# A pass over a tile in which VectorE picks the next tile's keys before it adds this tile's output, and TensorE makes the next similarities before this tile's output matmul

## The chip, the core and the metric

The kernel runs on one core of a Trainium2 chip. The metric is the device time of one execution in microseconds (us). A core has five engines with an instruction stream each: TensorE (PE in the rows; PEld is its weight load), VectorE (DVE), ScalarE (ACT), GpSimd (POOL) and SyncE (SP, which here only issues DMAs). Each works its stream off in order, and a semaphore wait in a stream holds everything behind it in that stream.

## What is computed

2048 rows of 256 numbers (2 batches of 1024) go through four layers, each added to the rows through a tanh gate: an attention on a context of 154 rows, a feed-forward layer with product keys, a second attention whose scores are tanh sums, and a mixture of 8 experts. The change lies in the pass that does the first two layers and feeds the third. Its feed-forward layer is, cut to what matters:

```python
x = x + tanh(g) * ffn(layernorm(x))          # the second layer
q = einsum('btd,ed->bte', hidden, W_q)       # queries
sim = einsum('pbthn,hkpn->pbthk', q, keys)   # similarities with 64 keys, two sides, 4 heads
scores_xy, idx_xy = top_k(sim, 8)            # the picked keys of either side
scores, pk = top_k(sx[..., :, None] + sy[..., None, :], 8)   # the 8 best of 64 pairs: experts
w = silu(einsum('btd,bthkd->bthk', hidden, down_embed[indices]) * softmax(scores))
out = silu(hidden @ W_up.T) @ W_down.T + einsum('bthk,bthkd->btd', w, up_embed[indices])
```

The third layer takes `layernorm(x)` after that, times a matrix W (the features), and forms tanh(feature + text row) for 154 text rows in each batch.

## The kernel before, in words

The 2048 rows are 16 tiles of 128. One pass of the loop, called `front(i)` in every engine's stream, ends tile i and brings on the tiles behind it: it does the expert part of the feed-forward layer of tile i, the attention of tile j = i + 1 with the queries and similarities of j's feed-forward layer, and the first steps of the attention of tile l = i + 2. There is no scheduler: the order of the work on each engine is the order in which the functions stand in that engine's `front`, and semaphores join the engines.

The names that the prediction uses, with their lines:

- `ffn_xn_t` (L867, VectorE) copies the turned, normalised rows of tile j out of PSUM. TensorE's `ffn_pq` (L1443) needs them and makes the queries; VectorE's `ffn_pq` (L888) copies these out (ScalarE does it at L577 in tiles 0 to 3); TensorE's `ffn_sims` (L1456) makes the similarities from that copy.
- `ffn_best(j)` (L897 to L915, VectorE) takes the similarities, and finds the best keys and pairs. `ffn_limits(j)` (L919 to L928) and `ffn_rows(j)` (L934 to L940) work out which experts they name. None of the three needs anything else of TensorE.
- `ffn_out(i, 0)` and `ffn_out(i, 1)` (L1483, TensorE) are the two halves of tile i's output matmul. `ffn_add(i)` (L1001, VectorE) adds the output to the rows, `last_norm(i)` (L871 to L873) takes their mean and variance, GpSimd takes the root (L492), `last_xn(i)` (L878 to L880) normalises, TensorE's `last_turn` (L1436) turns, `last_xn_t(i)` (L884) copies, TensorE's `ffn_feat(i)` (L1491) makes the features, and VectorE's `ffn_feat(i, u)` (L1007) stores them.
- `att_q(l)` (L1365 on TensorE, L803 on VectorE) makes the queries of the attention of tile l; `att_scores(l)` (L1376, TensorE) its scores, which VectorE's `att_shift` (L810) reads first of all in the next pass.

From tile 4 on, a pass also carries one round of the third layer: 78 tanh of 128x512 on ScalarE (L585) into a ring of 13 slots, each consumed by one small matmul (L1505) into the PSUM bank `pr`. The stretches `rows(a, b)` in TensorE's `front` say where those matmuls stand. Slots come free only as TensorE works off these stretches. VectorE's `rho_round` (L1013), the last step of a pass, copies the bank `pr` out, and waits for all 78 matmuls of the round:

```python
dve.wait_ge(h_used, (n + 1) * ROUND + RING)
```

The features of four tiles make a unit u of 512 columns, and a unit's four rounds run in the passes of the four tiles behind it (unit 0 from tile 4, unit 1 from tile 8, unit 2 from tile 12, unit 3 after the loop). At each such start ScalarE waits for the last feature store of the unit: `act.wait_ge(feat_done, (u + 1) * NTU)`. After the loop come the rest of the third layer and the experts, which the change doesn't touch.

Of the kernel before, what the change touches and what calls it, by code (L numbers as in the profile page):

```python
# [48 lines left out]
def build(nc, t, out):  # L49

    ctx = ExitStack()
    with ctx:
# [620 lines left out]
        def _(dve):  # L673
# [108 lines left out]
            def row_of(i):  # L782
                return x[:, i, :] if isinstance(i, int) else x[:, bass.ds(i, 1), :].rearrange("p i d -> p (i d)")
# [16 lines left out]
            def att_q(i):  # L800
                dve.wait_ge(q_made, i + 1)
                for c in range(DC):
                    v = nc.vector.tensor_scalar(q_t[:, c, :], pa[:, 1, c * P:(c + 1) * P], bq[:, c:c + 1], None, ALU.add)  # L803
                v.then_inc(q_ready, 1)
# [70 lines left out]
            def last_xn(i):  # L875
                dve.wait_ge(n_rstd_ready, i + 1)
                at = slice(i, i + 1) if isinstance(i, int) else bass.ds(i, 1)
                nc.vector.tensor_copy(mean3[:, at], n_stat[:, 0:1])  # L878
                nc.vector.tensor_copy(rstd3[:, at], n_rstd)
                nc.vector.tensor_scalar(n_xn, row_of(i), n_stat[:, 0:1], n_rstd, ALU.subtract, ALU.mult).then_inc(n_xn_ready, 1)  # L880
# [5 lines left out]
            def ffn_pq(i):  # L886
                dve.wait_ge(pq_made, i + 1)
                nc.vector.tensor_copy(pq_t, pf[:, 1, :]).then_inc(pq_ready, 1)  # L888
# [6 lines left out]
            def ffn_best(i):  # L895
                dve.wait_ge(sims_made, i + 1)
                nc.vector.tensor_copy(scores, pf[:, 1, :]).then_inc(sims_read, 1)  # L897
                dve.wait_ge(sims_read, i + 1)
                nc.vector.memset(carrier, 0.0)
                for r in range(2 * PH):  # L900
                    v = nc.vector.max(top_xy[:, 8 * r:8 * r + 8], scores[:, NK * r:NK * r + NK])
                ffn_link(i, 1, v, plain=True)
                for h in range(PH):
                    nc.vector.max_index(idx_u[:, 8 * h:8 * h + 8], top_xy[:, 8 * h:8 * h + 8], scores[:, NK * h:NK * h + NK])
                g4 = grid.rearrange("p (h i j) -> p h i j", h=PH, i=8)
                ffn_link(i, 2, nc.vector.tensor_tensor(g4, tx.unsqueeze(3).broadcast_to([P, PH, 8, 8]),
                                                       ty.unsqueeze(2).broadcast_to([P, PH, 8, 8]), ALU.add), plain=True)
                for h in range(PH):
                    v = nc.vector.max(top_s[:, 8 * h:8 * h + 8], grid[:, 64 * h:64 * h + 64])
                ffn_link(i, 3, v)  # L910

                ts = top_s.rearrange("p (h k) -> p h k", h=PH)
                for at, src, best in ((0, sc[:, 0:PH, 0:NX], tx), (16, sc[:, PH:2 * PH, :], ty), (80, ts, ts), (88, tx, tx), (96, ty, ty)):
                    w = src.shape[2]
                    v = nc.vector.tensor_tensor(e_in[:, :, at:at + w], src, best[:, :, 0:1].broadcast_to([P, PH, w]), ALU.subtract)  # L915
                v.then_inc(e_in_ready, 1)
# [81 lines left out]
            def ffn_add(i):  # L998
                xi = row_of(i)
                dve.wait_ge(ffn_made, i + 1)  # L1000
                norm_link(i, 1, nc.vector.scalar_tensor_tensor(xi, pf[:, 2, 0:D], gate[:, 6:7], xi, ALU.mult, ALU.add), plain=True)  # L1001
# [25 lines left out]
            def front(i, u, one=True, two=True, copies=True):  # L1027

                j, l = i + 1, i + 2
                if one:
                    att_shift(j, 0)
                ffn_picked(i)
                ffn_up(i)
                ffn_columns(i)
                if one:
                    att_shift(j, 1)
                ffn_gated(i)
                if one and copies:  # L1040
                    att_prob_t(j, 0)
                    att_prob_t(j, 1)
                ffn_weigh(i, 0)
                if one and copies:
                    att_prob_t(j, 2)
                ffn_weigh(i, 1)
                if one and copies:
                    att_prob_t(j, 3)
                ffn_silu(i, 2)
                if one and copies:  # L1050
                    att_prob_t(j, 4)
                ffn_silu(i, 0)
                if one and copies:
                    att_o(j)
                ffn_silu(i, 1)
                if one:
                    att_scale(j)
                ffn_sum(i, 0)
                if one:
                    att_att_t(j)  # L1060
                ffn_sum(i, 1)
                if one:
                    att_add(j)
                    ffn_norm(j)
                if two:
                    att_norm(l)
                if copies:
                    ffn_w_t(i, 0)
                if one:
                    ffn_xn(j)  # L1070
                if two:
                    att_xn(l)
                if copies:
                    ffn_w_t(i, 1)
                if one:
                    ffn_xn_t(j)
                if two:
                    att_xn_t(l)
                if one and copies:
                    ffn_pq(j)  # L1080
                ffn_add(i)
                last_norm(i)
                if two:
                    att_q(l)
                last_xn(i)
                if one:
                    ffn_best(j)
                last_xn_t(i)
                if one:
                    ffn_limits(j)  # L1090
                ffn_feat(i, u)
                if one:
                    ffn_rows(j)

            attention(0)
            take_mask(1)
# [10 lines left out]
            with dve.Fori(0, NTU) as i:  # L1107
                front(i, 0, copies=False)
# [218 lines left out]
        def _(pe):  # L1327
# [152 lines left out]
            def ffn_out(i, k):  # L1480
                pe.wait_ge(w_t_ready, i * 2 + k + 1)
                for e in range(4 * k, 4 * k + 4):
                    v = mm(pf[:, 2, 0:D], big2[:, e * P:(e + 1) * P], ue[:, e, :], start=False, stop=e == NE // P - 1)  # L1483
                if k == 1:
                    v.then_inc(ffn_made, 1)
# [39 lines left out]
            def front(i, b1, b2, tanh=None):  # L1525

                rows = (lambda k0, k1: tanh_rows(*tanh, k0, k1)) if tanh else (lambda k0, k1: None)
                one, two = b1 is not None, b2 is not None  # L1530
                j, l = i + 1, i + 2
                ffn_up(i)
                rows(0, 8)
                if one:
                    att_scores(j, b1, 1)
                rows(8, 16)
                ffn_g(i)
                rows(16, 20)
                ffn_down(i)
                rows(20, 28)  # L1540
                if one:
                    att_prob(j, 0)
                    att_prob(j, 1)
                if one:
                    att_prob(j, 2)
                    att_pv(j, b1, 0)
                rows(28, 32)
                if one:
                    att_prob(j, 3)
                    att_pv(j, b1, 1)  # L1550
                rows(32, 36)
                if one:
                    att_prob(j, 4)
                    att_pv(j, b1, 2)
                    att_pv(j, b1, 3)
                rows(36, 44)
                if one:
                    att_o(j)
                rows(44, 48)
                if one:  # L1560
                    att_out(j)
                rows(48, 52)
                if one:
                    att_wo(j)
                rows(52, 56)
                ffn_w(i, 0)
                rows(56, 60)
                ffn_w(i, 1)
                if one:
                    ffn_turn(j)  # L1570
                if two:
                    att_turn(l)
                ffn_out(i, 0)
                if one:
                    ffn_pq(j)
                ffn_out(i, 1)
                rows(60, 64)
                if two:
                    att_q(l)
                if one:  # L1580
                    ffn_sims(j)
                rows(64, 68)
                last_turn(i)
                if two:
                    att_scores(l, b2, 0)
                rows(68, 72)
                ffn_feat(i)
                rows(72, ROUND)
# [167 lines left out]
```

## Time and profile before

| | us |
|---|---|
| three runs | 1692.26, 1689.97, 1692.47 (median 1692.26) |
| the profiled execution: its own time | 1692.24 |
| its span, first to last instruction | 1690.4 |
| busy in the span: TensorE / VectorE / ScalarE | 1250.0 / 1056.6 / 1013.9 |

Read it by stages, since these shares are means over stages with different limits: tiles 0 to 3 take until about 331 us, tiles 4 to 15 until about 1095, the remaining tanh rounds until about 1290, the experts until about 1640, and the gathering of their rows the rest. The change acts in the first two only. There one pass takes about 62 us (tiles 0 to 3) or 65 us (tiles 4 to 14).

### The profile page before, as it was taken

Reading aid. Unit: us, or ns where it says so; the run is one execution under the profiler, and the core shown is the slowest. Engines: PE = TensorE matmul, PEld = TensorE weight load, DVE = VectorE, ACT = ScalarE, POOL = GpSimd, SP = SyncE. Lnnn points to the kernel's source line nnn. Section 1 sums busy time; section 2 is a strip of 40 time slices with the busy share of each in tenths; the row PEclk is TensorE's granted clock in tenths of the full one; section 3 lists DMA queues with packets and bytes.
Section 4 is the critical chain, followed back from the end, with each engine's and each line's share of the span. In section 5 each row is a group of like instructions: output and inputs, shape, how many; then the busy total and the mean of one; then the engine's idle time right before and its main releaser. Section 6 shows DMA issues by size and latency. Waiting matters only on the chain.

```text
span 1690.4 us, 26596 instructions
## 1 busy us (share of the span) xinstructions
PE 1250.0 (74%) x8534; PEld 762.5 (45%) x8535; DVE 1056.6 (63%) x2334; ACT 1013.9 (60%) x1728; POOL 97.0 (6%) x128
## 2 busy tenths in 40 slices
PE   4567566678878878778878887766764299999970
PEld 2345445434434434334434444211110289999960
DVE  3588789789898898898898898644512411111103
ACT  0122122397897897988988989999995033332320
POOL 0000000000000000000000000002210200000015
PEclk9768768799999989999999999877776599999995
DMA  6920000000000000000000000050001245555524
GB/s 205 363 92 0 0 0 0 1 1 3 2 1 3 1 11 3 0 2 2 0 11 3 0 3 3 1 208 27 28 28 35 81 165 177 183 186 185 176 99 133
DMA packets 51029, 102.29 MB, mean 61 GB/s; under 512 B 6552, under 2 KB 39832, under 8 KB 44312
## 3 DMA queue, kind: packets, MB, share of 16 engines
q1 hardware_dynamic: 47896, 93.13, 15.9%
q0 software_dynamic: 3072, 8.39, 1.6%
q8 instruction: 33, 0.54, 0.1%
q14 instruction: 28, 0.23, 0.0%
HBM read 71.78 MB, written 29.62 MB: 60 GB/s over the span
## 4 chain that ended last, share of the span: by engine, by line
PE 29%; ACT 26%; issue 22%; DVE 16%; POOL 3%; ACTq 2%; DMA 2%; SPq 1%; DVEq 0%; POOLq 0%
ACT arena L585 23%; PE pa L1669 8%; PE pf L1682 8%; PE pr L1505 3%; PE pf L1483 2%; DVE arena L949 2%; DVE arena L944 2%; ACT arena L555 2%; POOL arena L525 2%; DVE arena L810 1%; PE pf L1443 1%; PE pf L1463 1%; DVE arena L813 1%; PE pf L1468 1%; ACTq L585 1%
## 5 line engine op out<-in xcount | busy, mean ns | idle before, releaser
L585 ACT ACTIVATE arena<-arena 128x512 f32<-128x512 f32 x1248 | 775.3, 708 | 55.3 <-PE pr L1505 36.3
L1505 PE MATMUL pr<-arena 128*32 128x512 f32 x2496 | 376.1, 674 | 146.0 <-ACT arena L585 145.8
L661 ACT ACTIVATE arena<-pa,arena 128x128 f32<-128x128 f32 x312 | 89.2, 368 | 208.2 <-PE pa L1669 208.2
L1505 PEld LDWEIGHTS pr<-arena 128*32 128x32 f32 x2496 | 59.1, 113 | 329.4 <-ACT arena L585 285.3
L1669 PEld LDWEIGHTS pa<-arena 128*128 128x128 f32 x1248 | 146.8, 193 | 3.8 <-DVE arena L1292 0.9
L1669 PE MATMUL pa<-arena 128*128 128x128 f32 x1248 | 147.4, 276 | 1.1 <-DVE arena L1292 1.1
L1682 PE MATMUL pf<-arena 128*128 x624 | 143.5, 382 | 0.8 <-issue 0.8
L536 ACT ACTIVATE arena<-arena 128x1232 f32<-128x1232 f32 x32 | 39.4, 1230 | 164.2 <-DVE arena L813 164.2
L1682 PEld LDWEIGHTS pf<-arena 128*128 128x128 f32 x624 | 116.3, 191 | 16.7 <-issue 1.0
L1301 DVE TENSOR_TENSOR arena<-pf,arena 128x256 f32<-128x256 f32 x39 | 16.6, 425 | 133.6 <-PE pf L1682 133.6
L1292 DVE COPY arena<-pf 128x256 f32<-128x256 f32 x39 | 16.6, 425 | 133.4 <-PE pf L1660 133.4
L1463 PE MATMUL pf<-arena 128*128 128x512 f32 x128 | 80.7, 788 | 15.0 <-DVE arena L893 15.0
L982 DVE SCALAR_TENSOR_TENSOR arena<-arena 128x2048 f32<-128x2048 f32 x32 | 72.8, 2287 | 2.2 <-ACT arena L555 1.8
L971 DVE TENSOR_TENSOR arena<-arena,pf 128x2048 f32<-128x2048 f32 x32 | 72.5, 2280 | 0.0
L957 DVE TENSOR_TENSOR arena<-arena 128x4096 f32<-128x4096 f32 x16 | 70.8, 4426 | 0.6
L949 DVE TENSOR_TENSOR arena<-arena 128x4096 f32<-128x4096 f32 x16 | 70.7, 4419 | 0.0
L944 DVE TENSOR_TENSOR arena<-arena 128x4096 f32<-128x4096 f32 x16 | 70.6, 4415 | 0.0
L1450 PEld LDWEIGHTS pf<-arena 128*128 128x128 f32 x512 | 63.9, 206 | 9.3 <-issue 9.2
L1450 PE MATMUL pf<-arena 128*128 128x128 f32 x512 | 65.9, 291 | 0.0
L1483 PE MATMUL pf<-arena 128*128 128x256 f32 x256 | 65.8, 403 | 0.0
L1463 PEld LDWEIGHTS pf<-arena 128*128 128x128 f32 x128 | 31.4, 259 | 67.7 <-issue 41.1
L555 ACT ACTIVATE arena<-arena 128x2048 f32<-128x2048 f32 x32 | 59.6, 1899 | 2.0 <-DVE arena L971 1.9
(254 smaller groups left out, 1700.1 us busy)
## 6 DMA issues: line engine op xcount, KB each, us to landing
arena<-in_w SPq DMA_DIRECT2D x47, 1024.0 KB, 4.9
rows_d<-arena SPq DMA_DIRECT2D x1, 16512.0 KB, 55.3
arena<-rows_d SPq DMA_DIRECT2D x39, 128.0 KB, 4.0
outs_d<-arena SPq DMA_DIRECT2D x39, 128.0 KB, 1.8
arena<-in_x SPq DMA_DIRECT2D x2, 1024.0 KB, 10.7
out<-arena SPq DMA_DIRECT2D x4, 512.0 KB, 3.6
rho_d<-arena SPq DMA_DIRECT2D x64, 20.0 KB
arena<-rho_d SPq DMA_DIRECT2D x4, 320.0 KB, 3.3
```

Of the source, the lines that this page charges most:

```text
L555: nc.scalar.activation(big2[:, h], big1[:, h], ACT.Tanh, scale=0.5).then_inc(u_tanh, 1)
L585: nc.scalar.activation(ring[:, k % RING, :], feat_t[:, u, c, :], ACT.Tanh, bias=col).then_inc(h_ready, 1)
L661: v = nc.scalar.activation(hid_t[par][:, n], hid_acc[par][:, n], ACT.Gelu_apprx_tanh, bias=bias_up[:, bass.ds(e * FC + f, 1)])
L944: ffn_link(i, 12, nc.vector.tensor_tensor(b4, sc[:, PH:2 * PH, :].unsqueeze(2).broadcast_to([P, PH, NX, NK]), t16_.unsqueeze(3).broadcast_ ...
L949: nc.vector.tensor_tensor(b4, b4, e_in[:, :, 16:80].unsqueeze(2).broadcast_to([P, PH, NX, NK]), ALU.mult)
L982: v = nc.vector.scalar_tensor_tensor(big1[:, h], big2[:, h], 1.0, big1[:, h], ALU.add, ALU.mult)
L1450: v = mm(pf_flat[:, f * P:(f + 1) * P], w_up[:, k, f * P:(f + 1) * P], f_xn_t[:, k, :], start=k == 0, stop=k == 1)
L1463: v = mm(pf[:, n, :], f_xn_t[:, k, :], de[:, k, n * 512:(n + 1) * 512], start=k == 0, stop=k == 1)
L1483: v = mm(pf[:, 2, 0:D], big2[:, e * P:(e + 1) * P], ue[:, e, :], start=False, stop=e == NE // P - 1)
L1505: v = mm(pr[32 * j:32 * j + 32, :], window[:, c, 31 - r:63 - r], ring[:, kk % RING, :], start=r == 0 and c == 0, stop=last)
L1669: v = mm(hid_acc[par][:, f * P:(f + 1) * P], w1[par][:, k * FF + f * P:k * FF + (f + 1) * P], row_t[:, k * P:(k + 1) * P], start=k == 0, s ...
L1682: v = mm(y_acc[par], hid_t[par][:, f * P:(f + 1) * P], w2[:, bass.ds((e * FC + f) * D, D)], start=f == 0, stop=f == FC - 1)
```

## The change

Two `front` functions are written in another order; no instruction is added, dropped or altered. On VectorE `ffn_best(j)` goes ahead of `ffn_add(i)`, `ffn_limits(j)` ahead of `last_xn(i)`, and `ffn_rows(j)` ahead of `last_xn_t(i)`. On TensorE `ffn_pq(j)`, the rows 60 to 64 and `ffn_sims(j)` go ahead of both halves of `ffn_out(i)`, and `att_q(l)` goes behind them.

```diff
 (VectorE, front)
                 if one and copies:
                     ffn_pq(j)
+                if one:
+                    ffn_best(j)
                 ffn_add(i)
                 last_norm(i)
                 if two:
                     att_q(l)
+                if one:
+                    ffn_limits(j)
                 last_xn(i)
                 if one:
-                    ffn_best(j)
+                    ffn_rows(j)
                 last_xn_t(i)
-                if one:
-                    ffn_limits(j)
                 ffn_feat(i, u)
-                if one:
-                    ffn_rows(j)
 (TensorE, front)
+                if one:
+                    ffn_pq(j)
+                rows(60, 64)
+                if one:
+                    ffn_sims(j)
                 ffn_out(i, 0)
-                if one:
-                    ffn_pq(j)
                 ffn_out(i, 1)
-                rows(60, 64)
                 if two:
                     att_q(l)
-                if one:
-                    ffn_sims(j)
                 rows(64, 68)
                 last_turn(i)
```

TensorE in a pass of tiles 4 to 13, from the turned rows of tile j (L1430) and of tile l (L1358) on; L1505 are rows of the tanh round, - is before and + is now:

```order
 L1430 MATMUL pf<-arena 128x128 x2
 L1358 MATMUL pa<-arena 128x128 x2
-L1483 MATMUL pf<-arena 128x256 x4
-L1443 MATMUL pf<-arena 128x128 x8
-L1483 MATMUL pf<-arena 128x256 x4
-L1505 MATMUL pr<-arena 32x512 x4
-L1365 MATMUL pa<-arena 128x128 x4
-L1456 MATMUL pf<-arena 128x128 x4
+L1443 MATMUL pf<-arena 128x128 x8
+L1505 MATMUL pr<-arena 32x512 x4
+L1456 MATMUL pf<-arena 128x128 x4
+L1483 MATMUL pf<-arena 128x256 x8
```

The queries and similarities (L1443, L1456) now stand ahead of the output matmul (L1483). Between the two stands one group of rows instead of half an output matmul, a group of rows and the attention's queries.

VectorE at the end of the same pass before, from the copy of the turned rows (L884) to the first step of the next pass (L810):

```order
L884 COPY arena<-pf 128x256
L919 CAST arena<-arena 128x32
L921 MATCH_REPLACE arena<-arena 128x64 x4
...
L928 TENSOR_TENSOR arena<-arena 128x256
L1007 COPY arena<-pf 128x2x128
L934 TENSOR_REDUCE arena<-arena 128x32
...
L940 TENSOR_REDUCE arena<-arena 128x64
L1013 COPY arena<-pr 128x512
...
L810 TENSOR_REDUCE arena<-pa 128x8
```

Work of tile j stood between the copy L884 and the store L1007 (L919 to L928), and between that store and the round's copy L1013 (L934 to L940). The same place now:

```order
L880 TENSOR_SCALAR arena<-arena 128x256
L934 TENSOR_REDUCE arena<-arena 128x32
...
L940 TENSOR_REDUCE arena<-arena 128x64
L884 COPY arena<-pf 128x256
L1007 COPY arena<-pf 128x2x128
L1013 COPY arena<-pr 128x512
...
L810 TENSOR_REDUCE arena<-pa 128x8
```

L884, L1007 and L1013 now follow each other with nothing between them.

## Rows read from the trace of the kernel before

**Rows 1.** Busy time of the engines in one pass (tile 9 into 10); columns as named.

```profile
core 0: us, PE busy (x) PEld busy (x) DVE busy (x) ACT busy (x) POOL busy (x), PEclk, DMA share, GB/s
705.88:770.81 64.93, 52.90 (x403) 27.31 (x402) 58.12 (x116) 55.94 (x86) 1.65 (x3) 0.97 0.01 1
```

**Rows 2.** Timeline of VectorE, end of a pass: start us, us, engine, line, idle before.

```profile
704.36 0.42 DVE L867 COPY arena<-pf 128x256 f32<-128x256 f32 x1
...
707.71 0.69 DVE L888 COPY arena<-pf 128x512 f32<-128x512 f32 x1 [2.60 <-PE pf L1443]
709.57 0.48 DVE L1001 SCALAR_TENSOR_TENSOR arena<-pf,arena 128x256 f32 x1 [1.17 <-PE pf L1483]
...
711.53 0.61 DVE L803 TENSOR_SCALAR arena<-pa,arena 128x128 f32<-128x128 f32 x2 [0.60 <-PE pa L1365]
...
712.49 0.69 DVE L897 COPY arena<-pf 128x512 f32<-128x512 f32 x1
...
717.03 0.42 DVE L884 COPY arena<-pf 128x256 f32<-128x256 f32 x1
...
719.80 0.42 DVE L1007 COPY arena<-pf 128x256 f32 x1 [0.16 <-DVE arena L928]
720.14 0.41 DVE L934 TENSOR_REDUCE arena<-arena 128x32 f32<-128x256 f32 x1
...
723.31 0.69 DVE L1013 COPY arena<-pr 128x512 f32<-128x512 f32 x1 [0.25 <-DVE arena L940]
723.92 1.43 DVE L810 TENSOR_REDUCE arena<-pa 128x8 f32<-128x1232 f32 x1
```

**Rows 3.** Timeline of TensorE in the same stretch; x counts two records for one matmul.

```profile
705.72 1.95 PE L1443 MATMUL pf<-arena 128*128 128x128 f32 x16
707.50 1.90 PE L1483 MATMUL pf<-arena 128*128 128x256 f32 x8
...
710.33 1.16 PE L1365 MATMUL pa<-arena 128*128 128x128 f32 x8
711.32 1.06 PE L1456 MATMUL pf<-arena 128*128 128x128 f32 x8
...
713.31 0.44 PE L1436 MATMUL pf<-arena 128*128 128x128 f32 x2
...
715.04 1.06 PE L1505 MATMUL pr<-arena 128*32 128x512 f32 x8
717.50 1.16 PE L1491 MATMUL pf<-arena 128*128 128x128 f32 x8 [1.40 <-DVE arena L884]
718.59 1.92 PE L1505 MATMUL pr<-arena 128*32 128x512 f32 x12
```

**Rows 4.** Timeline of TensorE behind two long gaps.

```profile
600.84 1.94 PE L1505 MATMUL pr<-arena 128*32 128x512 f32 x8 [3.41 <-ACT arena L585]
...
1041.96 1.16 PE L1491 MATMUL pf<-arena 128*128 128x128 f32 x8 [3.07 <-DVE arena L884]
```

**Rows 5.** TensorE in two stretches behind such a gap: us, busy, granted clock, DMA.

```profile
341.04:347.06 6.02, 6.02 (x17) 0.75 0.00 0
600.84:608.36 7.52, 7.52 (x16) 0.60 0.00 0
```

**Rows 6.** Timelines of ScalarE and VectorE at the starts of units 1 and 0.

```profile
588.41 6.23 ACT L585 ACTIVATE arena<-arena 128x512 f32<-128x512 f32 x10 [6.25 <-DVE arena L1007]
...
599.67 1.22 DVE L893 SCALAR_TENSOR_TENSOR arena<-arena,pf 128x1024 f32<-128x1024 f32 x1 [0.80 <-ACT arena L540]
...
339.87 1.22 DVE L893 SCALAR_TENSOR_TENSOR arena<-arena,pf 128x1024 f32<-128x1024 f32 x1 [1.10 <-ACT arena L540]
```

**Rows 7.** Timeline of ScalarE where tile 14 passes into tile 15.

```profile
1044.99 1.95 ACT L585 ACTIVATE arena<-arena 128x512 f32<-128x512 f32 x3 [2.02 <-PE pr L1505]
```

**Rows 8.** Timelines of TensorE, ScalarE and VectorE at the end of tile 2's pass.

```profile
248.84 3.38 PE L1483 MATMUL pf<-arena 128*128 128x256 f32 x8
...
254.04 0.59 ACT L577 COPY arena<-pf 128x512 f32<-128x512 f32 x1 [6.43 <-PE pf L1443]
...
255.89 0.48 DVE L1001 SCALAR_TENSOR_TENSOR arena<-pf,arena 128x256 f32 x1 [6.38 <-PE pf L1483]
```

More of the change, by code:

```diff
@@ L1572, in front @@
                     att_turn(l)
-                ffn_out(i, 0)
                 if one:
                     ffn_pq(j)
+                rows(60, 64)
+                if one:
+                    ffn_sims(j)
+                ffn_out(i, 0)
                 ffn_out(i, 1)
-                rows(60, 64)
                 if two:
                     att_q(l)
-                if one:
-                    ffn_sims(j)
                 rows(64, 68)
```

## The prediction

> **What bounds the kernel now.** I read the busy time by stretches first. In a pass of tiles 4 to 14 VectorE is busy 58.12 of 64.93 us, ScalarE 55.94, TensorE 52.90 [rows 1]. None is full, so the order of waits decides, and VectorE, with the least room, is the one to follow. Second I read its timeline through the stretch that the change rewrites [rows 2]. Its waits for others lie here: 2.60 us for the queries (L888), 1.17 for the output matmul (L1001), 0.60 for the attention's queries (L803), 0.16 and 0.25 for itself. From the copy L867 (ends 704.78) to the first step of the next pass (L810, 723.92) pass 19.14 us. Whatever the change adds to or takes from that stretch is added to or taken from the pass, because the rest of a pass starts from L810. Third, TensorE's timeline [rows 3] shows what these waits are for. L1443 stood behind half an output matmul and started at 705.72, though its rows were there at 704.78. Near the end, L1491 waits 1.40 us for the copy L884 and runs 1.16 us, and six rows run behind it until 720.51. Before the change VectorE noticed neither: limits stood behind L884 and rows behind L1007.
>
> **The change, in a pass of tiles 4 to 13**, on the clock of rows 2 and 3. Nothing is added or dropped and no DMA moves, so only waits change.
>
> - Queries: L1443 starts at 704.8 instead of 705.72, so L888 starts 0.92 earlier, at 706.79.
> - Similarities: they need that copy (0.69 us), then 1.06 us (L1456) and some 0.08 for the two hand-overs (L1491 starts 0.05 after L884 ends). The rows 60 to 64 run during the copy. L897 starts at 706.79 + 1.83 = 708.62, and VectorE stands idle for about 1.2 us: a new wait that eats the 1.17 saved at L1001.
> - `ffn_best` takes 4.54 (712.49 to 717.03), so the add stands at 713.16. The output matmul takes two times 1.90 from 708.6 and is done by then. Add and norm take 1.36 (709.57 to 711.53 less the wait of 0.60), the attention's query copies and `last_xn` together 0.96 (711.53 to 712.49), limits 2.27 (717.03 to 719.64, less 0.34 for the copy), rows 2.92 (720.14 to 723.06). GpSimd's root is hidden behind limits. L884 then starts at 720.67 and ends at 721.09.
> - Now the end. L1491 starts 0.05 later and takes 1.16; VectorE waits for it some 1.25 us, since limits no longer stand there. The six rows start 1.09 behind L1491 (717.50, 718.59), run 1.92 and end at 724.16. The round's copy L1013 needs them, so VectorE waits again, some 1.4 us after its 0.42 us store, and L810 follows 0.61 later, at 724.8. That is 0.89 us later than 723.92. Ten passes: **+8.9 us**.
>
> **TensorE's gap.** `last_turn` (L1436) waits for `last_xn`, which is ready at 717.8, when before L1436 ran at 713.31. TensorE has worked off similarities, output, attention queries and one group of rows by 714.2 (708.6, two times 1.83, 0.99, 1.07). So it idles for about 3.6 us in each pass, with L1376, rows 68 to 72, the features and the last rows queued behind. The trace of before has no such gap at this place in these tiles; the nearest rows are others. After 3.41 us of waiting the four rows took 1.94 us instead of 1.06 [rows 3, 4], and the granted clock was 0.60 over 7.52 us: 3.0 us lost. After a like gap at 341 it was 0.75 over 6.02 us: 1.5 us lost [rows 5]; the levels are 0.5 and 1.0, 1.2 and 2.4 GHz. After 3.07 us the clock held, 1.16 us for L1491 [rows 4]: nothing lost. From L1436 to the end of rows 68 to 72 TensorE has 2.79 us of work (713.31 to 716.10), done at 720.64 at full clock, 0.5 ahead of L884's end. So the loss is 0, or 1.0, or 2.5 us in a pass. Nearest to 3.6 is the gap of 3.41; I take the smaller of its losses, 1.0, for tiles 4 to 14: **+11.0**, between 0 and 27.5. The Trainium skill ("TensorE: Matmul & The Clock Gate", HAM oscillation) speaks against this change: a loop that leaves TensorE idle for long between bursts has its clock throttled again in every pass. By that rule the loss stands in all eleven passes; rows 4 show one long gap without it.
>
> **Unit starts.** ScalarE starts a unit when L1007 is stored [rows 6], works twelve tanh and two exponentials, and only then does what L893 waits for; VectorE is already late there, by 1.10 at tile 4 and 0.80 at tile 8. L1007 now stands 2.5 us ahead of L810 (722.3, 724.8) instead of 4.12. So these waits grow by 1.65 at tiles 8 and 12. At tile 4 there is no round to copy, and only the store's 0.34 is left of 3.26: 2.9 more. Together **+6.2**, between 0 (if the tanh were late for another reason) and 7.
>
> **Tiles 14 and 15.** There ScalarE sets the pace, with hardly a wait. It restarts when the last rows come free, 1044.99, after 2.02 us [rows 7]. Those rows now end at 724.16 instead of 720.51 on the clock above: **+3.65**. In tile 15 rows 60 to 64 stand ahead of the output matmul whose features unit 3 waits for: **+1.1** (1.06 for a group), 0 if ScalarE isn't done by then.
>
> **Tiles 0 to 3.** ScalarE copies the queries here and TensorE begins at half clock: half an output matmul took 3.38 us instead of 1.90 [rows 3, 8]. L1443 can start at 248.84. At 3.5 us (1.95 at full, 3.9 at half clock), with ScalarE's 0.59 and 1.06 for the similarities, `ffn_best` starts at 254.1 and the add at 258.65, which is 2.76 later than 255.89. What follows the add took 12.73 (1.36, 0.96, 4.54, 2.61, 3.26) and takes 9.4 to 10.35, with the wait for L1491 at full or half clock. That is between -0.6 and +0.4 in a pass; I take **0**. If the clock stayed low through similarities and output, the add would come 3.8 later: +15 over four tiles.
>
> **Sum.** 8.9 + 11.0 + 6.2 + 3.65 + 1.1 + 0 = 30.9. The profiled execution's own time is 1692.24 (span 1690.4), the median of the runs 1692.26. 1692.2 + 30.9 = **1723 us**.
>
> **Rivals.**
>
> 1. The clock holds through the new gap, as behind 3.07 us [rows 4]. Then the sum is 19.9: 1712. For it: TensorE works without a pause for nine microseconds ahead of the gap. Against: 3.6 is longer than either gap shown.
> 2. The clock falls harder, 2.5 in a pass, or tiles 0 to 3 stay at the low clock: 16 us more, 1739.
> 3. Faster: the two new waits at the end cost less than I read. All that the change removes (0.92 + 1.17 + 0.60 + 0.16 + 0.25 = 3.1) less the wait for the similarities, 1.2, is 1.9 us a pass. So below 1.9 us for the waits ahead of L1007 and L1013 together the change gains; with both gone it is 11 times 1.9 and 2.4 in tiles 0 to 3: 1669. For it: ends of matmuls are modelled. Against: ScalarE restarts at the modelled end of the last rows (720.51 here; likewise at tile 14), and these waits follow from VectorE's own order.
> 4. ScalarE or TensorE, not VectorE, sets the pace of a pass, and VectorE's order is worth nothing: 1692. Against: ScalarE is idle for 9 of 64.93 us [rows 1].
>
> **Chances.** The forecast 0.45, rival 1 0.25, rival 2 0.12, rival 3 0.12, rival 4 0.06. No change means within 0.2%, 3.4 us, about what a measurement of this kernel can tell. Faster 0.12, same 0.06, slower 0.82. The range that holds 8 in 10 reaches from below rival 1, with 8 us for its terms, to near rival 2: 1704 to 1738.
>
> **What would show it.** Right: in the profile after, L888 waits about 1.7 instead of 2.60; L897 about 1.2; L1001 and L803 nothing; L1007 1.25 or more and L1013 1.4 or more; L1436 stands behind a gap of 3.6 us, and the clock falls behind it; a pass takes 66 to 67 us instead of 64.93. Wrong: L1007 and L1013 without waits, or a pass of 64 us or less; passes of 65.8 with a full clock speak for rival 1.

## The result and the profile after

The changed kernel took 1736.88 us (median of four runs, 1735.38 to 1740.59), the kernel before 1691.77 beside it. The ratio is 1.0272, with a 95% interval from 1.0252 to 1.0291: 45 us slower. The forecast was 1723, with a range of 1704 to 1738, so the result lies just inside its upper end. One run of the kernel before, beside e1 to e4 below, was in a slow state, at 2461.8 us, and counts in no ratio. The profiled execution after has a span of 1733.8 us against 1690.4, 43.4 more.

Where do these 43.4 us arise? L957 is a long VectorE step that stands once in every tile, so its starts mark the passes. From the one in tile 0 to the one in tile 3, before takes 187.8 us and after 187.7. The pass in which unit 0 starts gains 3.0 us. The ten passes of tiles 4 to 13 gain 33.0, tile 14 gains 6.1, tile 15 up to the start of unit 3 2.3, and nothing comes behind that. With −0.7 us at the start and −0.1 in tiles 0 to 3, this adds up to the +43.6 at which unit 3 starts. The ten passes can be read off one row each (timeline of VectorE: start, us, engine, line, operation). First before, tiles 4 and 14:

```profile
349.02 4.43 DVE L957 TENSOR_TENSOR arena<-arena 128x4096 f32<-128x4096 f32 x1
...
1000.74 4.42 DVE L957 TENSOR_TENSOR arena<-arena 128x4096 f32<-128x4096 f32 x1
```

and the same two after:

```profile
351.30 4.42 DVE L957 TENSOR_TENSOR arena<-arena 128x4096 f32<-128x4096 f32 x1
...
1035.97 4.42 DVE L957 TENSOR_TENSOR arena<-arena 128x4096 f32<-128x4096 f32 x1
```

651.7 us have become 684.7. Busy time hardly changed: one pass after, by stretches (columns as in [rows 1]; PEclk is the granted clock), and two pieces at the end of the same pass and just behind it:

```profile
675.50:743.00 67.50, 53.09 (x402) 27.04 (x401) 58.23 (x117) 55.80 (x86) 1.66 (x3) 0.97 0.01 1
...
736.40:741.70 5.30, 5.30 (x33) 1.98 (x32) 2.20 (x4) 2.14 (x4) 0.00 (x0) 0.74 0.00 0
741.70:745.00 3.30, 3.30 (x30) 2.75 (x25) 2.45 (x3) 2.98 (x6) 0.00 (x0) 1.00 0.06 12
```

VectorE is busy 58.23 us instead of 58.12 [rows 1], so nearly all of the 2.57 us by which this pass is longer are waits. VectorE's timeline at its end shows which, and answers [rows 2]:

```profile
723.51 0.69 DVE L888 COPY arena<-pf 128x512 f32<-128x512 f32 x1 [1.81 <-PE pf L1443]
725.59 0.69 DVE L897 COPY arena<-pf 128x512 f32<-128x512 f32 x1 [1.39 <-PE pf L1456]
...
730.13 0.48 DVE L1001 SCALAR_TENSOR_TENSOR arena<-pf,arena 128x256 f32 x1
...
737.82 0.42 DVE L884 COPY arena<-pf 128x256 f32<-128x256 f32 x1
740.64 0.42 DVE L1007 COPY arena<-pf 128x256 f32 x1 [2.39 <-PE pf L1491]
742.51 0.69 DVE L1013 COPY arena<-pr 128x512 f32<-128x512 f32 x1 [1.45 <-PE pr L1505]
743.12 1.43 DVE L810 TENSOR_REDUCE arena<-pa 128x8 f32<-128x1232 f32 x1
```

The wait for the queries (L888) has fallen from 2.60 to 1.81, and L1001 waits no more. A wait for the similarities has come (L897, 1.39), and two at the end: 2.39 for the features (L1007), where 0.16 stood, and 1.45 for the last rows (L1013), where 0.25 stood. L888, L897 and L1013 wait within 0.02 us of these figures in all ten passes. L1007 waits 2.24 to 3.18, and that it varies points at TensorE. Its timeline over the same stretch answers [rows 3]:

```profile
729.84 1.07 PE L1505 MATMUL pr<-arena 128*32 128x512 f32 x8
735.00 0.44 PE L1436 MATMUL pf<-arena 128*128 128x128 f32 x2 [4.09 <-DVE arena L880]
735.37 1.08 PE L1376 MATMUL pa<-arena 32*128 32x308 f32 x8
...
737.52 1.86 PE L1505 MATMUL pr<-arena 128*32 128x512 f32 x8
739.31 1.16 PE L1491 MATMUL pf<-arena 128*128 128x128 f32 x8
```

TensorE stands idle for 4.09 us ahead of `last_turn`. Behind that the same four rows take 1.86 us that took 1.07 just before the gap; the granted clock is 0.74 over 5.30 us. So L1491 starts at 739.31, 1.1 us after the copy it needs has ended (738.24). In other passes the low clock lasts longer, as here:

```profile
802.55 0.69 PE L1436 MATMUL pf<-arena 128*128 128x128 f32 x2 [4.10 <-DVE arena L880]
803.16 1.41 PE L1376 MATMUL pa<-arena 32*128 32x308 f32 x8
```

The gap is the same, but `last_turn` itself already takes 0.69 instead of 0.44. Over 7 us from L1436 on, the granted clock was 0.50 to 0.76 in all eleven passes from tile 4 to 14 after, and 1.00 in all eleven before, where no gap stood at this place.

On the page the loss comes out at ScalarE, in the row of the tanh (busy, mean ns, idle just before them), here of the kernel after:

```profile
L585 ACT ACTIVATE arena<-arena 128x512 f32<-128x512 f32 x1248 | 774.2, 708 | 123.2 <-PE pr L1505 83.9
```

Before, that row had 775.3 us of work and 55.3 us of idle time. The tanh are as long as ever, but ScalarE waits for slots that TensorE frees later. One should not read from it that TensorE is too slow: its waits are for VectorE (L880), whose own are for TensorE (L1491, L1505).

### The profile page after: what moved, and what is told of

Its sections match the earlier page's. It is cut to its first block, busy times and chain, and to the rows that moved or that the text cites. A ratio compares the mean times of both kernels' runs of the same rounds, so it can differ in the third digit from the quotient of the medians.

```text
span 1733.8 us, 26611 instructions
## 1 busy us (share of the span) xinstructions
PE 1264.8 (73%) x8534; PEld 764.2 (44%) x8535; DVE 1058.7 (61%) x2334; ACT 1012.8 (58%) x1728; POOL 97.1 (6%) x128
## 4 chain that ended last, share of the span: by engine, by line
PE 34%; ACT 26%; issue 20%; DVE 13%; POOL 3%; DMA 1%; ACTq 1%; SPq 1%; POOLq 0%; DVEq 0%
ACT arena L585 23%; PE pa L1669 8%; PE pf L1682 8%; PE pr L1505 6%; ACT arena L555 2%; POOL arena L525 2%; PE pf L1463 2%; PE pf L1468 1%; PE pf L1443 1%; PE pf L1450 1%; DVE arena L949 1%; DVE arena L944 1%; PE pf L1491 1%; DVE arena L810 1%; PE pa L1376 1%
## 5 line engine op out<-in xcount | busy, mean ns | idle before, releaser
L1505 PE MATMUL pr<-arena 128*32 128x512 f32 x2496 | 382.9, 684 | 145.2 <-ACT arena L585 145.2
L1505 PEld LDWEIGHTS pr<-arena 128*32 128x32 f32 x2496 | 59.8, 114 | 329.8 <-ACT arena L585 285.7
L1682 PEld LDWEIGHTS pf<-arena 128*128 128x128 f32 x624 | 116.3, 191 | 17.0 <-issue 1.3
L1463 PE MATMUL pf<-arena 128*128 128x512 f32 x128 | 71.1, 705 | 15.3 <-DVE arena L893 15.3
L957 DVE TENSOR_TENSOR arena<-arena 128x4096 f32<-128x4096 f32 x16 | 70.8, 4425 | 0.6
L1450 PEld LDWEIGHTS pf<-arena 128*128 128x128 f32 x512 | 59.3, 194 | 10.1 <-issue 10.0
L1450 PE MATMUL pf<-arena 128*128 128x128 f32 x512 | 61.5, 279 | 0.0
L1483 PE MATMUL pf<-arena 128*128 128x256 f32 x256 | 59.4, 384 | 0.0
L1468 PE MATMUL pf<-arena 128*128 128x256 f32 x256 | 59.3, 383 | 0.0
```

Of the source, the lines that this page charges most:

```text
L1450: v = mm(pf_flat[:, f * P:(f + 1) * P], w_up[:, k, f * P:(f + 1) * P], f_xn_t[:, k, :], start=k == 0, stop=k == 1)
L1463: v = mm(pf[:, n, :], f_xn_t[:, k, :], de[:, k, n * 512:(n + 1) * 512], start=k == 0, stop=k == 1)
L1468: v = mm(pf[:, 2, 0:D], up_t[:, f * P:(f + 1) * P], w_down[:, f, :], start=f == 0, stop=False)
L1505: v = mm(pr[32 * j:32 * j + 32, :], window[:, c, 31 - r:63 - r], ring[:, kk % RING, :], start=r == 0 and c == 0, stop=last)
L1682: v = mm(y_acc[par], hid_t[par][:, f * P:(f + 1) * P], w2[:, bass.ds((e * FC + f) * D, D)], start=f == 0, stop=f == FC - 1)
```

## The experiments

All are variations of the two kernels. "Pass" is the mean of the ten passes of tiles 4 to 13, and "tiles 0–3" that of the first three passes, both from the starts of one VectorE step. The clock is the granted one over 7 us from `last_turn` on, the lowest and highest of the passes of tiles 4 to 13. The kernel before had medians of 1693.8, 1694.7 and 1693.3 beside the experiments; the ratios go by these. e1 to e4 rest on two runs each.

| kernel | us | ratio to before | pass | tiles 0–3 | gap ahead of L1436 | clock behind it |
|---|---|---|---|---|---|---|
| before | 1691.8 | | 65.17 | 62.59 | none | 1.00 |
| after | 1736.9 | 1.0272 [1.0252, 1.0291] | 68.47 | 62.56 | 3.9–4.2 | 0.60–0.76 |
| e1_vector_half | 1790.8 | 1.0573 [1.0526, 1.0620] | 72.20 | 65.9 | 8.3–8.5 | 0.58–0.74 |
| e2_tensor_half | 1738.1 | 1.0262 [1.0191, 1.0333] | 68.21 | 64.2 | 0.8–1.1 | 0.84–1.00 |
| e3_norm_first | 1739.8 | 1.0272 [1.0228, 1.0316] | 68.38 | 62.9 | 1.8–2.0 | 0.76–0.97 |
| e4_gap_filled | 1721.5 | 1.0164 [1.0120, 1.0208] | 66.91 | 62.7 | 1.1–1.4 | 1.00 |
| e5_rows_last | 1715.8 | 1.0122 [1.0103, 1.0140] | 66.35 | 62.9 | 1.8–2.0 | 0.76 or 1.00 |
| e6_rows_split | 1695.4 | 1.0005 [0.9996, 1.0015] | 65.42 | 61.2 | 1.8–2.0 | 0.76 or 1.00 |
| e7_copy_late | 1692.9 | 0.9992 [0.9977, 1.0006] | 65.05 | 61.2 | 1.8–2.0 | 0.76 or 1.00 |
| e8_up_in_gap | 1686.2 | 0.9964 [0.9950, 0.9977] | 64.38 | 61.4 | none | 1.00 |

**Each half alone.** e1 has the new order on VectorE alone, e2 on TensorE alone.

> VectorE's new order alone, TensorE's order as before. Theory (VectorE's order is what is paid, by the waits it lays open): the similarities come as late as before, 12.4 us into the end of the pass, so the picks cannot start earlier than before (wait for the similarities some 4 us), and the add, the root, the turn and the copies stand 7 to 8 us later; the waits at the feature store and at the round's copy stay (2.3 to 3.1 and 1.45). A pass grows from 64.93 to about 70.6 to 71.3, ten of them +60, with unit starts, tiles 0 to 3 and tile 14 some +85: about 1775 us. Rival (TensorE's half is what costs, VectorE's half is free or a gain): a pass of 65 or less, about 1692 us or less.

> TensorE's new order alone, VectorE's order as before. Theory: the output matmul now ends behind queries, rows and similarities, at 712.2 instead of 709.5, so VectorE waits some 4.8 us at the add (1.17 before) and 1.8 at the query copy (2.60 before); no wait at the feature store or the round's copy, and no gap of over 2 us ahead of last_turn. A pass grows by 2.1 to 67.0; tiles 0 to 3 by 1.9 each: about 1692 + 21 + 2 + 1 + 8 = 1724 us. Rival (TensorE's half is the useful one): a pass of 64.9 or less and 1692 us or less.

With VectorE's half alone a pass is 7 us longer. VectorE picks keys first, but TensorE still makes the similarities behind the whole output matmul. Timeline of VectorE and, last, of TensorE in e1:

```profile
758.35 0.69 DVE L888 COPY arena<-pf 128x512 f32<-128x512 f32 x1 [2.60 <-PE pf L1443]
763.07 0.69 DVE L897 COPY arena<-pf 128x512 f32<-128x512 f32 x1 [4.02 <-PE pf L1456]
...
772.49 0.69 PE L1436 MATMUL pf<-arena 128*128 128x128 f32 x2 [8.46 <-DVE arena L880]
```

The similarity wait is 4.02, the gap has grown to 8.46, and the two waits at the end are those of the kernel after (here 3.31 and 1.45). With TensorE's half alone the loss lies at another place, in VectorE's add (timelines of VectorE and TensorE in e2):

```profile
739.64 0.48 DVE L1001 SCALAR_TENSOR_TENSOR arena<-pf,arena 128x256 f32 x1 [4.99 <-PE pf L1483]
...
742.43 0.44 PE L1436 MATMUL pf<-arena 128*128 128x128 f32 x2 [1.07 <-DVE arena L880]
...
747.31 1.16 PE L1491 MATMUL pf<-arena 128*128 128x128 f32 x8 [2.08 <-DVE arena L884]
```

L1001 waits 4.99 instead of 1.17. The waits at L897, L1007 and L1013 are those of before again. In most of these passes the clock falls behind the second gap, some 2.08 us ahead of L1491, and four of these, at 67.7 to 67.8, are no longer than the first pass, where it held (67.7): on VectorE `ffn_limits` stands ahead of the store of the features and covers the delay. Two passes take 69.1, and in both the clock fell earlier, in the middle of the pass, just ahead of a place where VectorE waits for TensorE (L844). TensorE and VectorE in a pass of the first kind, then VectorE in one of the second:

```profile
473.32 1.87 PE L1491 MATMUL pf<-arena 128*128 128x128 f32 x8 [2.07 <-DVE arena L884]
...
475.62 0.42 DVE L1007 COPY arena<-pf 128x256 f32 x1 [0.16 <-DVE arena L928]
...
726.53 0.42 DVE L844 TENSOR_TENSOR arena<-pa,arena 128x256 f32<-128x256 f32 x1 [1.74 <-PE pa L1423]
```

So VectorE's half needs TensorE's (1790.8 us alone, 1736.9 with it), while TensorE's half costs as much alone as with VectorE's (1738.1), by another wait. The waits at the end come from VectorE's half, and a fallen clock costs only where somebody waits for TensorE. Both halves cost more than expected, by 16 and 14 us. Of the 2.75 us that a pass of e2 has more than the usual 64.93, 3.82 − 0.79 − 0.60 = 2.4 are the three waits (L1001, L888, L803). Its first passes are longer by 1.6 us each, since the add waits there too.

**The gap on TensorE: shortened, and filled.** e3 does `last_xn` ahead of `ffn_limits`, so that `last_turn` can start sooner. e4 leaves VectorE as after and has TensorE make three 128x512 matmuls in the gap whose result nobody reads.

```diff
 (e3: VectorE, front)
                 if two:
                     att_q(l)
-                if one:
-                    ffn_limits(j)
                 last_xn(i)
                 if one:
+                    ffn_limits(j)
                     ffn_rows(j)
 (e4: TensorE, front)
                 rows(64, 68)
+                if one:
+                    for k in range(3):
+                        mm(pf[:, 0, :], ident, de[:, 0, 0:512], start=True, stop=True)
                 last_turn(i)
```

> The changed kernel with last_xn ahead of ffn_limits, everything else as changed: last_turn is released 2.3 us earlier, so TensorE's gap of 4.1 us shrinks to 1.8 or less, while VectorE has the same work ahead of its copy and the same two waits behind it. Theory (the gap lowers TensorE's clock, which makes the features late by 1.0 to 1.7 us in a pass): the wait at the feature store falls from 2.3 to 3.1 to about 1.25, the wait at the round's copy stays 1.45, a pass is 66.3 to 66.5, and the whole is 16 to 18 us shorter than the change: about 1720 us. Rival (the features are late for another reason, as the order of TensorE's work): the waits stay, about 1737 us.

> The changed kernel with three needless 128x512 matmuls of the identity (2.7 us, into a bank nobody reads) in TensorE's gap ahead of last_turn; no order is altered. Theory (the clock falls because TensorE idles 4.1 us there): with a gap of 1.4 us left the granted clock stays at full behind it, the wait at the feature store falls to about 1.25, the wait at the round's copy stays 1.45, passes 66.3 to 66.6: about 1720 us. Rival 1 (the clock has nothing to do with it): 1737 us. Rival 2 (the added matmuls come in the way of last_turn): longer than 1737 us.

e3 missed by 20 us, and its row on TensorE says why (its lines are one less than those of the kernel after; timeline):

```profile
740.77 0.44 PE L1435 MATMUL pf<-arena 128*128 128x128 f32 x2 [2.02 <-DVE arena L880]
...
746.40 2.03 PE L1490 MATMUL pf<-arena 128*128 128x128 f32 x8 [2.83 <-DVE arena L884]
748.36 2.65 PE L1504 MATMUL pr<-arena 128*32 128x512 f32 x12
```

The gap ahead of `last_turn` has shrunk from 4.09 to 2.02. What was taken from it stands ahead of the features as a second gap of 2.83, and now the features themselves run slowly, 2.03 instead of 1.16, and the last rows 2.65 instead of 1.92, both with VectorE waiting for them. The gap was moved behind work that nobody was waiting for, to just ahead of work that VectorE does wait for.

e4 came out as expected. Timelines of TensorE (L1585 are the needless matmuls) and VectorE, and a stretch behind `last_turn`:

```profile
727.55 2.84 PE L1585 MATMUL pf<-arena 128*128 128x512 f32 x6
731.71 0.44 PE L1436 MATMUL pf<-arena 128*128 128x128 f32 x2 [1.32 <-DVE arena L880]
...
735.01 1.16 PE L1491 MATMUL pf<-arena 128*128 128x128 f32 x8 [0.50 <-DVE arena L884]
...
736.33 0.42 DVE L1007 COPY arena<-pf 128x256 f32 x1 [1.38 <-PE pf L1491]
...
732.00:739.00 7.00, 6.50 (x51) 3.20 (x50) 4.04 (x8) 3.42 (x6) 0.00 (x0) 1.00 0.00 0
```

Needless work makes the kernel 15.4 us faster (1736.9 to 1721.5). The clock stays at 1.00, L1491 waits for its copy again instead of being late, and L1007 waits 1.38 instead of 2.39. This separates the two costs: of the 45 us some 15 are the clock, and some 28 (1721.5 − 1693.8) are there at full clock. The Trainium skill ("TensorE: Matmul & The Clock Gate", HAM oscillation) describes a loop that is throttled anew in each round because TensorE is left waiting between its bursts, there for a DMA, and advises loops that leave no such wait. Both agree with these runs: the clock is low in all passes with the gap (0.60 to 0.76), high in all ten with the gap filled.

**The waits at the end: work between the copies.** If L1007 and L1013 wait because nothing stands between the three copies, work put back there must take the waits away. e5 is e3 with `ffn_rows` behind the store again, ahead of L1013; on VectorE it differs from the kernel before in `ffn_best` ahead of the add and `ffn_limits` ahead of the copy L884. e6 then cuts `ffn_rows` in two, its first two steps ahead of the feature store and the rest behind it, and puts rows 60 to 64 back behind the output matmul in tile 15. e7 also moves the second copy of the turned expert weights, `ffn_w_t(i, 1)`, behind `ffn_xn_t(j)`, so that TensorE gets the rows for the queries earlier.

```diff
 (VectorE, front, against after; e5 has ffn_rows(j) whole, behind ffn_feat)
                 if copies:
                     ffn_w_t(i, 0)
-                if copies:
-                    ffn_w_t(i, 1)          (e7 only)
 ...
                     ffn_xn_t(j)
+                if copies:
+                    ffn_w_t(i, 1)          (e7 only)
 ...
-                if one:
-                    ffn_limits(j)
                 last_xn(i)
                 if one:
-                    ffn_rows(j)
+                    ffn_limits(j)
                 last_xn_t(i)
+                if one:
+                    ffn_rows(j, 0)         (e6, e7)
                 ffn_feat(i, u)
+                if one:
+                    ffn_rows(j, 1)         (e6, e7)
```

> The changed kernel with VectorE's last steps as before the change (last_xn, limits, last_xn_t, feature store, rows) and only ffn_best ahead of the add; TensorE's order as changed. Theory (what is paid are the waits that the new order lays open behind the copy of the turned rows, and the clock behind TensorE's long gap): rows cover the last tanh rows again, so the wait at the round's copy goes from 1.45 to none; the feature store still waits some 1.3 us, at full clock, since the copy now comes right after the limits and TensorE has no gap above 2 us there. A pass is 65.2 to 65.5 instead of 67.5 to 68.2, tiles 14 and 15 are 3 us longer than before: about 1698 us. Rival (the picks ahead of the add are what costs, wherever the rest stands): a pass stays above 67, about 1735 us.

> As the run before this one, with the rows cut in two: the first two steps (1.1 us) ahead of the feature store, the rest behind it, so that both waits are covered; and in tile 15, where there are no picks, TensorE's order as before. Theory: the feature store waits 0.4 or less, the round's copy not at all; what is left are the waits for queries (1.81) and similarities (1.39). A pass is 64.3, 0.6 below 64.93; the store is 1 us nearer to the next pass, which costs 1 us at each of the three unit starts, and the last rows of tile 14 end 1.5 us later: about 1688 to 1691 us, 0 to 4 us faster than before. Rival (the clock falls elsewhere or ScalarE holds the pace): 1692 us or more.

> As the run before this one, with the second copy of the turned weights (0.61 us) behind the copy of the next tile's turned rows instead of ahead of it, so that it runs while VectorE waits for the queries. Theory (queries, their copy and similarities are now the chain that VectorE waits on): they start some 0.4 us earlier, the wait for the queries falls by 0.6, a pass is 63.9: about 1684 to 1687 us. Rival (TensorE's output matmul, which needs that copy, becomes late and VectorE waits at the add): no gain over the run before, or a loss.

e5, e6 and e7 came out 18, 4 and 6 us above what was expected of them. Each was reckoned at full clock, and in each the clock falls in four of the ten passes. In e5 the wait at L1013 fell from 1.45 to 0.25, where it was before. The best passes take 65.5, but not all do. Two of its passes, timeline of TensorE, have the same gap and go apart:

```profile
660.76 0.44 PE L1436 MATMUL pf<-arena 128*128 128x128 f32 x2 [2.01 <-DVE arena L880]
661.12 1.39 PE L1376 MATMUL pa<-arena 32*128 32x308 f32 x8
...
794.91 0.44 PE L1436 MATMUL pf<-arena 128*128 128x128 f32 x2 [2.02 <-DVE arena L880]
795.28 0.80 PE L1376 MATMUL pa<-arena 32*128 32x308 f32 x8
```

In the first the clock falls right behind a gap of 2.01 us, L1007 then waits 3.02, and the pass is longer by some 2 us; in the second, with 2.02, it holds, and L1007 waits 1.44. e6 gains 20 us over e5, about half of it in the ten passes. The first steps of `ffn_rows` cover most of the wait for the features: the store, L1009 here, waits 0.58 at full clock (timeline of VectorE in e6).

```profile
717.23 0.42 DVE L1009 COPY arena<-pf 128x256 f32 x1 [0.58 <-PE pf L1495]
```

And tiles 0 to 3 become 1.4 us shorter each than before. With that the change costs nothing any more (1.0005), and e7 takes another 0.4 us off a pass at full clock (64.51 to 64.14; L888 waits 1.22), but its time, 0.9992, is still not to be told from no change: the clock falls in four of its ten passes, which are 65 to 67 us long. This is one (timeline of TensorE in e7, where the lines of TensorE are four more, and a stretch):

```profile
714.09 0.69 PE L1440 MATMUL pf<-arena 128*128 128x128 f32 x2 [2.02 <-DVE arena L880]
...
714.09:721.09 7.00, 7.00 (x42) 2.81 (x42) 4.80 (x19) 3.27 (x6) 0.00 (x0) 0.76 0.00 0
```

**Useful work in the gap.** What e4 did with needless matmuls can be done with needed ones. In e8 the first half of the next tile's up matmuls, which stand at the start of the next pass, goes into the gap of e7. The wait that stood ahead of all of them now stands ahead of the second half only, and the first half of tile 0 is done ahead of the loop.

```diff
 (TensorE, front)
-                ffn_up(i)              (start of the pass)
+                ffn_up(i, 1)           (its second half)
 ...
                 rows(64, 68)
+                if one:
+                    ffn_up(j, 0)       (the first half, of the next tile)
                 last_turn(i)
```

> The kernel with the rows split in two and the second weights copy late (1692.9 against 1694.7), and in it the first half of the next tile's up matmuls (L1456 chunks 0 to 3 of ffn_up, four of eight per pass) moved on TensorE from the start of the next pass into the gap of about 2.0 us ahead of last_turn. Theory (the clock loss behind that gap is all that keeps these passes above 64.1 us; useful work in the gap holds the clock as the needless matmuls did): passes of 64.1 us in all of tiles 4 to 13 instead of a mix of 64.1 and 65.2 to 65.9, the granted clock at 1.0 behind the gap, so about 1685 to 1688. Rival (the gap is only moved: up matmuls are missing at the start of the next pass, where TensorE then waits, and the clock falls there, or last_turn stands behind the moved matmuls and the features come later): passes stay at 65 or more in several tiles, 1692 or above. In tiles 0 to 3 both expect no change worth 1 us a pass.

The result is as expected. Eight of its ten passes take 64.13 to 64.16 us or a little less, and the two others are the starts of units 1 and 2 (65.46 and 65.74). Timelines of TensorE and VectorE, and the stretch behind `last_turn` (in e8 L1455 are the up matmuls, L1440 is `last_turn`, L1009 the store of the features, L1015 the round's copy):

```profile
709.23 2.05 PE L1455 MATMUL pf<-arena 128*128 128x128 f32 x16
711.31 0.44 PE L1440 MATMUL pf<-arena 128*128 128x128 f32 x2
...
715.43 0.42 DVE L1009 COPY arena<-pf 128x256 f32 x1 [0.58 <-PE pf L1497]
717.88 0.69 DVE L1015 COPY arena<-pr 128x512 f32<-128x512 f32 x1 [0.25 <-DVE arena L942]
...
711.31:718.31 7.00, 7.00 (x54) 3.68 (x55) 5.96 (x21) 4.42 (x8) 0.00 (x0) 1.00 0.00 0
```

The moved matmuls take the 2 us that TensorE had idle, `last_turn` does not wait behind them, and the clock is 1.00. At 1686.2 us the kernel is faster than before by 0.36% (interval 0.23 to 0.50%; the slowest of its six runs took 1690.2, the fastest of ten of the kernel before beside it 1690.7), and than the changed one by some 50 us. So an order with the picks ahead of the add can pay, though by little, once its waits are covered and its gap is filled. The later copy and the divided up matmuls were not tried in the kernel before, so how much of the gain is the change's own stays open; without either, at full clock, a pass of e6 takes 64.51 against 64.93.

## Why the prediction was right, and where it was not

Its direction and its two main causes held: two waits at the end of a pass in place of those that the change takes away, and a gap on TensorE behind which the clock falls. But the sum of 30.9 was 14 us short of 45.1. In the ten passes of tiles 4 to 13, the term for the pass at full clock (with the unit starts) was some 5 us too small and that for the clock some 4; one pass, that of tile 12, brought 1.4 that the sum doesn't have, and tiles 14 and 15 were 2.6 short.

- **Queries, similarities.** L888 was to wait about 1.7 and L897 about 1.2; they wait 1.81 and 1.39 in the passes of tiles 4 to 13. L1001 and L803 wait no more, as said. From L888 to L897 pass 2.08 us instead of the 1.83 reckoned, because the similarities, at 1.16, and the hand-overs are a little longer than the terms taken.
- **The two waits at the end.** L1007 was to wait 1.25 or more and L1013 1.4 or more. At full clock (e4) they wait 1.25 to 1.38 and 1.45 to 1.47: both as reckoned.
- **The pass without the clock.** Here one term was mis-sized: +0.89 was forecast, and e4's ordinary passes, at 66.52, have +1.59, so passes of 66 to 67 us came at full clock only, and 67.4 to 68.2 after. The missing 0.7 are small sums on the way to L884: 0.13 up to L888, 0.25 up to L897, 0.18 from there to L884 (0.15 of it a wait at L878 for the last step of `ffn_limits`), and 0.1 to 0.2 in the waits behind. None is large, but all point the same way and come ten times. With the unit starts, the ten passes of e4 cost 17.4 us more than before, where 8.9 + 3.3 = 12.2 were forecast. The pass of tile 8 cost nothing in e4, only because before it was 1.7 longer than usual.
- **The gap and the clock.** The gap was forecast at about 3.6 and is 3.9 to 4.2. That the clock falls behind it in each pass was right. Its price was the second mis-sized term: I took 1.0 a pass, the smaller of two losses. The ten passes after and in e4 differ by 684.7 − 669.1 = 15.6 us. About 1.4 of that lies in the pass of tile 12 (69.61). There the clock also fell at the unit's start and in the middle of the pass, and VectorE waits 1.30 at L824 and 0.78 at L844 (0.14 each in an ordinary pass). Before, the pass of tile 8 has nearly the same two waits and takes 66.65; that the clock is what brings them was not tested. The remaining 14.2 are 1.4 a pass: passes that lose about 1.0 (67.5) stand beside some that lose 1.7 (68.2). Behind the gap of 3.41 us, the nearest there was, 3.0 us had been lost [rows 5], which should have pulled the term up. With 1.4 a pass the sum would have been about 35.
- **Unit starts.** 2.9 at tile 4 (measured 3.0), 1.65 at tiles 8 and 12. There L893 waits 2.20 both times, 1.40 and 1.63 more than before; at tile 4 4.36 instead of 1.10 [rows 6]. Here after, VectorE:

```profile
342.15 1.22 DVE L893 SCALAR_TENSOR_TENSOR arena<-arena,pf 128x1024 f32<-128x1024 f32 x1 [4.36 <-ACT arena L540]
...
615.53 1.22 DVE L893 SCALAR_TENSOR_TENSOR arena<-arena,pf 128x1024 f32<-128x1024 f32 x1 [2.20 <-ACT arena L540]
```

- **Tile 14.** 3.65 and 1.0 for the clock were forecast, 6.1 came. ScalarE restarts late, as said (against [rows 7]), but the last six rows run wholly at the low clock, 3.64 us instead of 1.92. Timelines of TensorE and ScalarE after:

```profile
1078.21 0.69 PE L1436 MATMUL pf<-arena 128*128 128x128 f32 x2 [4.30 <-DVE arena L880]
...
1083.51 3.64 PE L1505 MATMUL pr<-arena 128*32 128x512 f32 x12
...
1087.17 1.95 ACT L585 ACTIVATE arena<-arena 128x512 f32<-128x512 f32 x3 [3.78 <-PE pr L1505]
```

- **Tile 15.** 1.1 were forecast for four rows ahead of the output matmul, and 2.3 came. The rows wait for ScalarE's tanh first, a wait that the change puts ahead of the output matmul together with them, and VectorE's wait at L1001 grows from 2.78 to 4.84. Timeline of TensorE after:

```profile
1128.48 1.06 PE L1505 MATMUL pr<-arena 128*32 128x512 f32 x8 [0.80 <-ACT arena L585]
1129.47 3.73 PE L1483 MATMUL pf<-arena 128*128 128x256 f32 x16
```

- **Tiles 0 to 3.** 0 forecast, −0.1 measured over three passes. In tile 2 both terms came as reckoned: the add stands 2.7 later (2.76 forecast), and what follows it is 2.8 shorter (2.4 to 3.3). The half-clock case of +15 did not come.

Of the rivals, the first (the clock holds) describes e4: 1712 against 1721.5, and over half of the difference lies in the ten passes. The second has the nearest number, 1739, but not by what it says: the clock cost 1.4 a pass and not 2.5, and tiles 0 to 3 cost nothing. The fourth would have left 1692. The third, that the change gains where the two last waits vanish, comes nearest in e8, though far from its 1669, and e8 has other orders too. It reckoned 1.9 us a pass with no wait left at the end; e8 gains 0.79 (64.93 to 64.14), mainly because 0.58 and 0.25 are left there, 0.26 has come at L878 for GpSimd's root, and the similarities cost 1.39 instead of 1.2 and longer hand-overs.

Why a gap of 2.0 us costs the clock in some passes and not in others of the same kernel stays open; no run tried to tell that apart.

## What to carry to other kernels

When a step is pulled ahead on one of two engines that feed each other, look at what it leaves uncovered: here the picks went ahead, and three copies were left standing in a row at the end of the pass, each with nothing to do while TensorE made its input. Follow the engine that has room too: a wait of a few us can cost it its clock, and the price is paid behind the gap, by whoever waits for the work there, so move such a gap to where nobody waits or put needed work into it, and check by needless work first what filling it is worth. When a term's bounds come from two rows and one is taken, say which way the small terms lean as well: ten passes multiply each tenth of a us.

## What the runs showed of the hardware

- Needless matmuls can shorten a kernel: three of 128x512 for each tile took 2.84 us per pass of an idle TensorE, kept the granted clock at 1.00 instead of 0.60 to 0.76 over the 7 us behind, and saved 15.4 us of 1737.
- Gaps of 2.01 and 2.02 us in the same place of the same kernel were followed by a clock of 0.76 and of 1.00. The length of the gap alone doesn't settle it, and in the trace of before 3.07 us went by without a loss [rows 4]. In e2 the clock fell behind a gap of 2.07 us (0.87 over 7 us from L1436 on) without making the pass longer, 67.7 as with 1.00; where it fell in the middle of a pass, that pass took 69.1.
